# The one-hot of the chosen expert compares a float table with the unsigned integer that the search leaves, without a cast between them

## What was changed

The buffer `ix`, its semaphore and the step `number_f` (a copy of one unsigned integer per partition to a float) go. The step `one_hot` waits for the search instead, and its second operand is the search's first result, as unsigned integer, broadcast along the row. The table `iota3` stays float, the result too, and so does the place of every other step in the list.

```diff
@@
-        ix = sb("ix", [P, 2, 1], F32, pc)
@@
-                def number_f(t):
-                    h = t % 2
-                    dve.wait_ge(c_i8, t + 1)
-                    nc.vector.tensor_copy(ix[:, h, :], i8[:, h, 0:1]).then_inc(c_ix, 1)
-
                 def one_hot(t):
                     h = t % 2
                     if t >= 2:
                         dve.wait_ge(c_trh, t - 1)
-                    dve.wait_ge(c_ix, t + 1)
-                    nc.vector.tensor_tensor(hm[:, h, FC:FC + P], iota3[:], ix[:, h, :].to_broadcast([P, P]),
+                    dve.wait_ge(c_i8, t + 1)
+                    nc.vector.tensor_tensor(hm[:, h, FC:FC + P], iota3[:], i8[:, h, 0:1].to_broadcast([P, P]),
                                             ALU.is_equal).then_inc(c_oh, 1)
@@
-                    (0, once(edge_share, 1)), (21, fourwise(shifts_up)), (11, number_f), (4, positive),
+                    (0, once(edge_share, 1)), (21, fourwise(shifts_up)), (4, positive),
                     (0, once(weight_sum, 1)), (11, one_hot), (0, once(inverse, 1)), (14, add_experts), (11, routed),
```

More of the change, by code:

```diff
@@ L984, in gnn_ffn @@
         (c_mn, c_df, c_f, c_s, c_den, c_rd, c_w, c_ta, c_ts, c_o, c_ex, c_xq, c_x1, c_nm, c_sq, c_ve, c_rs,
-         c_tr1, c_x1T, c_up, c_hb, c_m8, c_i8, c_ix, c_oh, c_hm, c_trh, c_hT, c_dn, c_x2, c_nm2, c_sq2, c_ve2, c_rs2,
+         c_tr1, c_x1T, c_up, c_hb, c_m8, c_i8, c_oh, c_hm, c_trh, c_hT, c_dn, c_x2, c_nm2, c_sq2, c_ve2, c_rs2,
          c_sc, c_gs, c_b2) = (
-            sem("c_" + n) for n in ("mn df f s den rd w ta ts o ex xq x1 nm sq ve rs tr1 x1T up hb m8 i8 ix oh hm "
+            sem("c_" + n) for n in ("mn df f s den rd w ta ts o ex xq x1 nm sq ve rs tr1 x1T up hb m8 i8 oh hm "
                                     "trh hT dn x2 nm2 sq2 ve2 rs2 sc gs b2").split())
```

## What the kernel has to compute

```python
# x: (10000, 512); 15000 edges src -> dst, self loops among them
x = x + gat(_layernorm(x), edges, W_l, W_r, att, bias)      # 8 heads, softmax over each node's edges
x = x + ffn(_layernorm(x), Wr, br, W1, b1, W2, b2)          # below
x = x + gcn(_layernorm(x), edges, W, b)
x = x + hashed_moe(_layernorm(x), hash_proj, M1, M2)        # 64 experts, 2 of them per node

def ffn(x, Wr, br, W1, b1, W2, b2):                         # E = 8 experts, hidden size 32
    topk_logits, topk_idx = jax.lax.top_k(x @ Wr + br, 1)
    gate = jax.nn.softmax(topk_logits, axis=1)
    out = 0
    for e in range(8):
        h = jax.nn.relu(x @ W1[e] + b1[e])
        out = out + jnp.where((topk_idx == e), gate * (h @ W2[e] + b2[e]), 0.0)
    return out
```

## Baseline

| | us |
|---|---|
| median of 3 runs | 2879.75 |
| lowest, highest | 2875.34, 2882.14 |
| profiled execution, its own time | 2881.02 |
| its span in the trace | 2879.3 |
| VectorE (DVE) busy in it | 1834.7 (64%) |
| GpSimd (POOL) busy | 1782.8 (62%) |
| TensorE (PE) busy | 2203.0 (77%) |
| ScalarE (ACT) busy | 920.6 (32%) |

### Profiler output for the unedited kernel

One profiled execution on the slowest core, in us unless ns is written; L12 is line 12 of the kernel. 1 busy time (PEld: TensorE's weight loads), 2 busy tenths in 40 slices (PEclk: granted clock), 3 DMA queues, 4 the chain that ended last, 5 costly groups with the idle time before them and its releaser, 6 DMA issues. The chain is left out here.

```text
span 2879.3 us, 43583 instructions
## 1 busy us (share of the span) xinstructions
PE 2203.0 (77%) x11554; PEld 1295.1 (45%) x11554; DVE 1834.7 (64%) x5185; ACT 920.6 (32%) x2016; POOL 1782.8 (62%) x2144
## 2 busy tenths in 40 slices
PE   8999999937777736999977859999998477775000
PEld 3444444425555524666644425666665244443000
DVE  5777777524444439999951115777777477776666
ACT  1111111124445514677773424555555000000000
POOL 4555555566666428888736634777776656564776
PEclk9999999968989968999999979999999599997555
DMA  6655555458888746788749956666763499996999
GB/s 203 225 183 187 187 189 187 158 161 255 266 257 257 225 139 192 240 265 265 239 183 312 361 208 235 211 218 220 214 215 129 147 362 384 359 365 235 362 345 370
DMA packets 361541, 699.30 MB, mean 243 GB/s; under 512 B 51513, under 2 KB 85139, under 8 KB 361297
## 3 DMA queue, kind: packets, MB, share of 16 engines
q1 hardware_dynamic: 239816, 399.95, 40.6%
q0 software_dynamic: 76720, 218.39, 24.0%
q10 hardware_dynamic: 44761, 78.17, 7.6%
HBM read 426.08 MB, written 287.44 MB: 248 GB/s over the span
## 5 line engine op out<-in xcount | busy, mean ns | idle before, releaser
L2079 POOL DMA_INDIRECT xg<-n_rows,ids x219 | 219.2, 1001 | 143.1 <-issue 50.4
L148 PE MATMUL psum<-wl,xT 128*128 128x512 f32 x632 | 288.8, 600 | 0.0
L148 PE MATMUL psum<-wg,yT 128*128 128x512 f32 x632 | 286.0, 595 | 0.0
L148 PE MATMUL psum<-wr,xT 128*128 128x512 f32 x632 | 284.1, 592 | 0.0
L337 ACT ACTIVATE xb<-xa,xsc 128x512 f32<-128x512 f32 x79 | 64.2, 813 | 480.3 <-POOL xsc L397 480.3
L2251 POOL DMA_INDIRECT q<-slot_outputs,qs x158 | 167.7, 1061 | 75.1 <-issue 47.6
L1654 POOL DMA_INDIRECT slot_tokens<-sl x158 | 167.1, 1057 | 70.7 <-issue 66.0
L384 POOL TENSOR_TENSOR ve<-mv,epst 128x1 f32<-128x1 f32 x79 | 51.0, 646 | 254.2 <-DVE mv L439 254.2
L684 POOL DMA_INDIRECT gl<-xl_rows,idx x118 | 132.8, 1125 | 106.7 <-DVE vv L736 64.9
L148 PEld LDWEIGHTS psum<-wr,xT 128*128 128x128 f32 x632 | 120.1, 190 | 151.2 <-issue 151.2
L148 PE MATMUL psum<-wc,x1T 128*128 128x264 f32 x632 | 162.8, 402 | 32.4 <-DVE hb L1218 24.9
(11 more groups left out here) (322 smaller groups left out, 5454.6 us busy)
## 6 DMA issues: line engine op xcount, KB each, us to landing
slot_outputs<-yo ACTq DMA_DIRECT2D x54, 1024.0 KB
x_rows<-x SPq DMA_DIRECT2D x158, 256.0 KB
edge_sums<-eo SPq DMA_DIRECT2D x29, 1056.0 KB
edge_sums<-go SPq DMA_DIRECT2D x29, 1024.0 KB
xT<-in_xTt SPq DMA_DIRECT2D x79, 256.0 KB
xl_rows<-xl SPq DMA_DIRECT2D x79, 256.0 KB
xr_rows<-xr SPq DMA_DIRECT2D x79, 256.0 KB
residual_rows<-xb SPq DMA_DIRECT2D x79, 256.0 KB
```

The costliest lines, as they stand in the source:

```text
L148: last = nc.tensor.matmul(ps, lhs[:, k, :], rhs[:, k, :], start=(k == 0), stop=(k == DK - 1))
L2079: pool.indirect_dma_start(xg[:, t % 8, :], None, XN3, bass.IndirectOffsetOnAxis(ids[:, t:t + 1], 0), bounds_check=NP - 1, oob_is_err=False ...
```

## Expected

The prediction took VectorE to bound the first node stage. Of at most 5.5 us for 79 casts at 0.07 us, it counted three tiles in four, a gain of 4.1 us, giving 2875.7 us, range 2868 to 2883.

## Timing with the edit

The edit cost 0.64% of the run time.

The changed kernel takes 2895.99 us (median of 12 runs, 2887.66 to 2904.89) against 2877.85 us (12 runs, 2867.73 to 2888.36) for the kernel before. The ratio is 1.0064, with a 95% interval of 1.0047 to 1.0082: the change makes it slower by 0.6%, 18.1 us between the medians.

What follows compares the result with a forecast made beforehand.

Steps and rivals of the forecast that it cites:

- VectorE bounds the stage: First node stage: VectorE busy for the whole 100 us between 1200 and 1300 us, GpSimd for 82.79 us.
- a cast takes 0.07 us of the engine, not its 0.14 us: Cast in each of 79 tiles: overlapping instruction ends leave 0.07 us of VectorE, 5.5 us at most over all.
- the masking waits for the sum's end: Last instruction of a tile (L1247): its 0.89 us read as a wait until GpSimd's sum (L1059) is done.
- the exclusion between the two engines: Two-SBUF-input VectorE instructions and SBUF-reading GpSimd ones exclude each other; sum takes 1.93 us beside the comparison, 1.29 after.
- The step that failed: GpSimd's sum, seemingly held back by VectorE's work ahead of it, moves forward with that work when the cast goes.
- three casts in four would be gained: In one tile of four GpSimd's own chain sets the pace; the others gain 79 x 3/4 x 0.07 = 4.1 us.
- The rival that I priced: Comparison at half pace through the integer operand: adds 16.6 us less the 4.1, 2892 us; slower by over 0.2%: 0.13.

## Afterwards

### Why the prediction was wrong

I forecast 2875.7 us, a gain of 4.1 us, with a range of 2868 to 2883 and 13% for a loss; it is 2895.99 us, a loss of 18.1 us.

The main cause: without the cast, GpSimd's sum of the two attention parts gets ahead of VectorE's one-hot (or of the small weight sum) in 45 of 79 tiles, and VectorE, which is the limit of this stage, stands until that sum is over: all 35 long one-hots end within 0.16 us after the end of a sum. With the sum replaced by a fill that reads nothing, no one-hot was above 0.30 us, and the kernel without the cast took 2847.21 us against 2850.55 us with it, so the loss was gone. 35 one-hots of 79 take about 1.36 us instead of 0.28, and 10 weight sums take about 1.25 us instead of 0.18; before it was 1 and 3. The stage, from the first to the last start of the own part's product, grows by 17.5 us (377.6 to 395.1). Summed from each instruction's start to the next one's in that stretch, the one-hots hold VectorE 36.7 us longer and the weight sums 7.6 us, while the maskings hold it 22.1 us less and the casts' 4.3 us are gone: 17.9 us together. So 22 us fall on 41 more lost turns, 0.54 us each. It is only 0.54 and not the full 1.08 us by which such a one-hot is longer, because one of VectorE's instructions waits for this sum in nearly every tile anyway: the masking did, at 0.88 us instead of 0.42, and where the one-hot has waited it no longer does. What is lost is the overlap: the addition of the second layer's result, 0.61 us from its start to the next instruction's, ran beside the sum and now runs behind it.

Point by point:

- That VectorE bounds the stage was right: it is busy for 100 of 100 us before and after.
- That a cast takes 0.07 us of the engine, not its 0.14 us, was right. With GpSimd's sum replaced by a fill that reads nothing, a tile without the cast was shorter by that much: from one start of the ELU step (L1211, without the cast L1210) to the one of the next tile were 4.24 us (1299.86 to 1304.10) with the cast and 4.17 us (1299.74 to 1303.91) without. The whole stretch gained 2.8 us there, and not 5.5. Only 69 of the 79 casts lie in it, 4.3 us by their starts; the one-hots held VectorE 0.6 us longer without the cast, and it stood idle 1.2 us longer. These are sums over one trace of each.
- That the masking waits for the sum's end was right, and so was the exclusion between the two engines. With the fill in the sum's place, the masking took 0.36 to 0.43 us in all tiles.
- The step that failed is the next one: that the sum, held back by VectorE's work ahead of it, would move forward with that work, so that three casts in four would be gained, 4.1 us. That takes the order of turns as fixed, and no term of the forecast stood for a lost turn. The 41 more lost turns cost 22 us. The sum starts while the residual step is running, and at that step's end both it and the one-hot want the same turn. Nothing in the program fixes who has it, and the change altered what came before. With one cast moved one place earlier and nothing else, the kernel took 1.0166 times the time of before (1.0127 to 1.0205), with 53 long one-hots and 19 long weight sums.
- The rival that I priced, a slower comparison through the integer operand, came to a near time (2892 us) by a wrong way. With the integer operand and the cast left in, the ratio to the kernel before was 1.0002 (0.9979 to 1.0024) and the one-hot's median 280 ns; with a constant float operand and no cast it was 1.0044 (1.0021 to 1.0066), with the same 35 long one-hots. The operand's type plays no part.

The Trainium skill's page "SBUF — State Buffer", section "Who interferes with whom", says that a VectorE instruction with two SBUF inputs contends with a GpSimd instruction that reads SBUF, and not with one that only writes it. The Trainium skill's page "SBUF — State Buffer", section "Summary: rules for kernel authors", says that of such a pair the second one to issue blocks fully until the first is done. These runs agree: the sum delays the one-hot by 1.08 us and the fill does not; and the addition (L1260), which has one input in PSUM, keeps its 0.68 us beside the sum. I had cited that rule and used it for the waits of the kernel before, but not to ask who would win after the change.

What stays open is which condition decides the turn. By the starts in the profile there is no threshold: in the changed kernel the sum's start lies ahead of the one-hot's by 0.24 or 0.38 us in most tiles where the one-hot loses and by about 0.45 us in most where it wins (but 0.37 to 0.39 us in three); before, it wins at 0.31 us (1303.21 to 1303.52), and with the cast one place earlier it loses at 0.45 us. What stands between the own part's product, whose end the sum waits for, and the residual step goes with the outcome inside the changed kernel: with nothing there 35 of 38 one-hots lost, with a small instruction there 0 of 15. But with the cast one place earlier all 15 of those lost too.

### What to carry to other kernels

Where VectorE and GpSimd work side by side on SBUF, an instruction's worth is not its length alone: look for pairs of two-operand instructions of VectorE between which a GpSimd instruction is already waiting, since even a small edit ahead of them can hand the turn to the other engine, as two did here. Look in the profile for an instruction with two durations far apart under one line (0.28 and 1.36 us here); when the one that waits is followed by work that could have run beside the other engine, that overlap is the price of each lost turn. Read such an effect also against the direction of the edit: a removed instruction can cost more than it ever took.

### What the runs showed of the hardware that was not expected

- The winner of the shared turn was regular where the program's order stayed the same, and changed much with that order, by one trace of each: the changed kernel and the one without cast and with a float constant lost exactly as often (35 one-hots and 10 weight sums), the kernel before 1 and 3 (3 and 3 with the integer operand), and moving one 0.07 us instruction by one place brought 53 and 19.
- The Trainium skill's page "SBUF — State Buffer", section "Who interferes with whom", says that issue order decides who blocks. The starts seen here don't bear that out as a rule to predict by: at 1303.21 us the sum had started 0.31 us ahead of the one-hot, and the one-hot still went through in 0.28 us. The sum's start lay inside the residual step, so a start in the profile need not be the moment of issue. The Trainium skill's page "Perfetto Trace Analysis", section "GPSIMD Engine Instruction", warns that a GpSimd instruction's span in a profile is unreliable, which may be why; no run here tells the two apart.
- A comparison of a float table with an unsigned integer, broadcast along 128 elements, takes as long as one with a float: 280 ns at the median in both.
